# The opening of an attention and FFN kernel: one norm, the positions, two memsets and some products of identities are set elsewhere

### What is the reference?

```python
x = x + xattn(layernorm(x), ctx, ctx, W_q, W_k, W_v, W_o, pos_q, pos_k, mask)
x = x + ffn(layernorm(x), W_exp, b_exp, up_weights, up_bias, down_weights, W_con, b_con, down_bias)

def xattn(query, keys, values, ...):
    Q, K, V = query @ W_q.T, keys @ W_k.T, values @ W_v.T          # 16 heads of 16
    scores = Q K^T / 4 - slope[h] * (query_pos - key_pos)
    scores = where(mask == 0, -inf, scores)
    m = max(scores); e = exp(scores - m)
    return (e / (1 + sum(e))) @ V @ W_o.T

def ffn(x, ...):
    h = butterfly(x @ W_exp + b_exp, up_weights)
    h = butterfly(gelu(h + up_bias), down_weights)
    return h @ W_con + b_con + down_bias
```

### Which lines change?

Loads (SyncE): group 1's x is loaded behind the second of the four attention weights; the store of the first groups' positions moves from the first opening step to the second, behind the store of group 0's key parts and ahead of the stack loads. GpSimd: the two memsets of ones for the values' tiles leave the place right behind the first norm; the even tile's stands behind the low part of the context, the odd one's at the start of the second opening step. Group 1's norm (statistics, reciprocal root, application) moves on VectorE and GpSimd from the second opening step into the first. The split of the positions is cut in two: the first half ends the first opening step, the second half and the split of the fourth weight stand behind group 0's key rests. ScalarE waits for one memset where it waited for two. TensorE starts with 24 products of the bf16 identity (128x128 by 128x512), written to banks that are written anew before anything reads them.

```diff
--- before.py
+++ after.py
@@ -65,6 +65,7 @@
 LAG = 2
 UP_TMP, DOWN_TMP = 4, 2
 STACK_DMAS = 8
+WARM_UP = 24
 
 
 FACTOR_AT = [HC * (2 ** (k + 1) - 2) for k in range(BLOCK_STAGES)]
@@ -534,7 +535,7 @@
                 def step(butterfly, maxima, attend, project, value):
                     if attend:
                         move_max(attend, GB - 1)
-                    if project and project.start + 1 < G and (attend or not maxima):
+                    if project and project.start + 1 < G and (attend or value and not maxima):
                         load_x(project.n + 1, (project.start + 1) % 2)
                     if project and project.start == 0:
                         sp.dma_start(all_masks.rearrange("p b n -> p (b n)"), masks).then_inc(all_masks_in, 16)
@@ -548,6 +549,10 @@
                         sp.dma_start(wet[:], w_exp_t).then_inc(wet_in, 16)
                     if value:
                         store_parts(value, (2, 3))
+                    if value and value.start == 0:
+
+                        sp.wait_ge(pos_split, 1)
+                        store_positions(0, 2)
                     if maxima:
                         move_max(maxima, 0)
                     if maxima and not attend:
@@ -569,10 +574,6 @@
                         for half in range(2):
                             wait_apart(sp, ctx_split[half], g.n + 1)
                         load_ctx(g.n + 1)
-                    if project and project.start == 0:
-
-                        sp.wait_ge(pos_split, 1)
-                        store_positions(0, 2)
                     if g:
 
                         for half in range(2):
@@ -596,6 +597,8 @@
                     sp.dma_start(wa[:, w], w_attn[:, w]).then_inc(wa_in[w], 16)
                     if w == 0:
                         load_ctx(0)
+                    if w == 1:
+                        load_x(1, 1)
                 sp.dma_start(posi[:], pos).then_inc(pos_in, 16)
                 for t, src in ((slope, slopes), (outb, out_bias)):
                     sp.dma_start(t[:], src).then_inc(pos_in, 16)
@@ -660,8 +663,10 @@
                     keys_ahead = value and not attend
                     if keys_ahead:
                         third_parts(value, (2, 3))
-                    if project and not maxima:
+                    if project and not value:
                         norm_rstd(pool, project.n)
+                    if value and value.start == 0:
+                        nc.gpsimd.memset(values[1][:], 1.0).then_inc(ones_ready, 1)
                     for u in range(GB):
                         for i in ((0, 1), (2, 3), (4, 5), (6, 7))[u]:
                             mix_pool(butterfly, maxima, i)
@@ -676,14 +681,14 @@
                     mix_pool(butterfly, maxima, 2 * GB)
                     if butterfly == "products":
                         norm_rstd(pool, G)
-                    if project and project.start == 0:
-                        for r in range(2):
-                            nc.gpsimd.memset(values[r][:], 1.0).then_inc(ones_ready, 1)
                     if project:
 
                         wait_apart(pool, ctx_high, 2 * project.n + 1)
                         nc.gpsimd.tensor_tensor(cl[:, 0], ctx_raw[:, 0], ch[:, 0].bitcast(F32), ALU.subtract)\
                             .then_inc(ctx_split[0], 1)
+                        if project.start == 0:
+                            nc.gpsimd.memset(values[0][:], 1.0).then_inc(ones_ready, 1)
+                            norm_rstd(pool, 1)
                         third_parts(project, (0, 1))
 
                 opening(step)
@@ -804,7 +809,7 @@
                         take_blocks(0)
                     if value:
                         if value.start < 2:
-                            act.wait_ge(ones_ready, 2)
+                            act.wait_ge(ones_ready, value.start + 1)
                         take_values(value, 0)
                     if value and butterfly != "up blocks":
                         take_values(value, 1)
@@ -914,7 +919,7 @@
                     nc.vector.tensor_tensor(w_low_part[w][:], wa[:, w], w_high_part[w][:].bitcast(F32), ALU.subtract)\
                         .then_inc(w_split, 1)
 
-                def split_positions():
+                def positions_high():
 
                     dve.wait_ge(pos_in, 48)
                     for side in range(2):
@@ -924,17 +929,23 @@
                     nc.vector.tensor_copy(posp[:, :, 0], posf[:]).then_inc(pos_hi, 1)
                     dve.wait_ge(pos_hi, 1)
                     nc.vector.tensor_tensor(posr[:], posf[:], posp[:, :, 0], ALU.subtract).then_inc(pos_rest, 1)
+
+                def positions_low():
+
                     dve.wait_ge(pos_rest, 1)
                     nc.vector.tensor_copy(posp[:, :, 1], posr[:]).then_inc(pos_mid, 1)
                     dve.wait_ge(pos_mid, 1)
+                    nc.vector.tensor_tensor(posp[:, :, 2], posr[:], posp[:, :, 1], ALU.subtract).then_inc(pos_split, 1)
                     nc.vector.tensor_tensor(bias_sum[:], outb[:, 0], outb[:, 1], ALU.add).then_inc(bias_ready, 1)
-                    nc.vector.tensor_tensor(posp[:, :, 2], posr[:], posp[:, :, 1], ALU.subtract).then_inc(pos_split, 1)
 
                 def step(butterfly, maxima, attend, project, value):
                     keys_ahead = value and not attend
                     if keys_ahead:
                         for n in (2, 3):
                             make_rest(value, n)
+                    if keys_ahead and not maxima:
+                        positions_low()
+                        split_weight(3)
                     if keys_ahead and maxima:
                         dve.wait_ge(masked_full, 1)
                         nc.vector.tensor_reduce(most_masked[:], TURN[0:GB, :], AX_X, ALU.max).then_inc(most_found, 1)
@@ -943,7 +954,7 @@
                     for i in range(2 * GB):
                         if maxima:
                             reduce_max(maxima, i)
-                        if project and not maxima and i == 1:
+                        if project and not value and i == 1:
                             norm_apply(dve, project.n, project.n)
                         if value and i in (1, 2) and not keys_ahead:
                             make_rest(value, i + 1)
@@ -953,7 +964,7 @@
                             dve.wait_ge(x_in[project.start % 2], 16 * (round_of(project) + 1))
                         if project and maxima and i < 2:
                             norm_stats(project.n, range(2 * i, 2 * i + 2))
-                        if project and i == (2 if maxima else 0):
+                        if project and i == (2 if maxima else 0) and (maxima or not value):
                             if not maxima:
                                 norm_stats(project.n, range(GB))
                             norm_measure(dve, project.n)
@@ -1001,7 +1012,9 @@
                         nc.vector.tensor_tensor(cl[:, 1], ctx_raw[:, 1], ch[:, 1].bitcast(F32), ALU.subtract)\
                             .then_inc(ctx_split[1], 1)
                         if project.start == 0:
-                            split_positions()
+                            dve.wait_ge(x_in[1], 16)
+                            norm_stats(1, range(GB))
+                            norm_measure(dve, 1)
                         if project.start == 1:
                             dve.wait_ge(all_masks_in, 16)
                             for n in range(2):
@@ -1010,8 +1023,9 @@
                         for n in range(2):
                             make_rest(project, n)
                         if project.start == 0:
+                            norm_apply(dve, 1, 1)
                             split_weight(2)
-                            split_weight(3)
+                            positions_high()
                     if attend:
                         for c in range(2):
                             bank_is_full(dve, 1, "output", attend, c)
@@ -1268,6 +1282,10 @@
                             if butterfly == "up blocks" and c == 0:
                                 exp_blocks(attend, 3)
 
+                for _ in range(WARM_UP):
+                    nc.tensor.matmul(SLOT[1][:, 0, :].rearrange("p (h n) -> p h n", n=P), ident_bf[:, :],
+                                     ident_bf[:, None, :].to_broadcast([P, 4, P]), start=True, stop=True)
+
                 opening(partial(step, True))
 
                 step(True, None, *groups(0))
```

### What does the profiler show before the change?

How to read it: one execution, slowest core, us unless ns; L and a number is a source line. 1 busy time by engine, 2 the same in 40 slices (tenths; PEclk the granted TensorE clock), 3 DMA queues, 4 the chain that set the end, 5 groups by cost and what they waited for, 6 DMA issues and landing times. The chain is left out here.

```text
span 508.1 us, 11114 instructions
## 1 busy us (share of the span) xinstructions
PE 457.7 (90%) x4208; PEld 386.3 (76%) x4208; DVE 314.9 (62%) x644; ACT 286.6 (56%) x533; POOL 185.8 (37%) x323
## 2 busy tenths in 40 slices
PE   0849869999999999998988796999999999999996
PEld 0646647978878797886866565899999999998995
DVE  5857749686896968679397354435455464446342
ACT  2433246677776877766595653555645455555451
POOL 4244325177585867734085320203031120303010
PEclk9978979999999999999997998999999999999999
DMA  8789797978759494868800000001101010101011
GB/s 252 254 250 238 231 225 237 273 225 219 219 173 242 135 243 140 219 198 280 229 5 5 0 3 3 1 1 41 41 0 41 0 41 0 41 0 41 1 41 43
DMA packets 28927, 61.36 MB, mean 121 GB/s; under 512 B 5090, under 2 KB 22242, under 8 KB 25314
## 3 DMA queue, kind: packets, MB, share of 16 engines
q1 hardware_dynamic: 28884, 60.77, 41.7%
HBM read 42.80 MB, written 17.56 MB: 119 GB/s over the span
## 5 line engine op out<-in xcount | busy, mean ns | idle before, releaser
L1379 PEld LDWEIGHTS psum<-attend_mem,attend_mem 128*128 128x128 f32 x768 | 97.9, 191 | 3.3
L1379 PE MATMUL psum<-attend_mem,attend_mem 128*128 128x256 f32 x768 | 100.2, 283 | 0.0
L1333 DVE TENSOR_TENSOR attend_mem<-odd_stack_mem,attend_mem 128x512 fp32r<-128x512 f32 x64 | 48.3, 755 | 83.3 <-ACT attend_mem L1319 83.3
L1367 PE MATMUL psum<-project_mem,value_mem 128*128 128x512 f32 x384 | 96.3, 392 | 1.4 <-PEq L473 1.4
L1318 ACT ACTIVATE odd_stack_mem<-psum,hid_bias 128x512 f32<-128x512 f32 x64 | 44.1, 690 | 86.7 <-PE psum L1367 85.2
L847 DVE TENSOR_REDUCE neg_max<-psum 128x4 f32<-128x512 f32 x128 | 81.3, 679 | 16.8 <-PE psum L1046 16.3
L1367 PEld LDWEIGHTS psum<-project_mem,value_mem 128*128 128x128 f32 x384 | 69.0, 189 | 13.8 <-issue 1.6
L1299 POOL TENSOR_TENSOR odd_stack_mem<-x_all,bias_sum 128x1024 f32<-128x1024 f32 x8 | 19.2, 2400 | 155.1 <-DMA out_x<-odd_stack_mem 134.4
L700 ACT ACTIVATE exps_mem<-psum 128x512 f32<-128x512 f32 x128 | 69.0, 594 | 5.7 <-PE psum L1046 5.7
L628 POOL TENSOR_TENSOR project_mem<-project_mem,project_mem 128x512 bf16<-128x512 f32 x32 | 37.6, 1186 | 29.8 <-ACT project_mem L740 29.8
L1046 PE MATMUL psum<-odd_stack_mem,odd_stack_mem 102*128 102x128 bf16 (+1 forms) x512 | 42.5, 223 | 6.3 <-DMA odd_stack_mem<-pos_scr 3.1
(11 more groups left out here) (113 smaller groups left out, 756.0 us busy)
## 6 DMA issues: line engine op xcount, KB each, us to landing
part_scr<-project_mem SPq DMA_DIRECT2D x32, 384.0 KB, 4.0
attend_mem<-part_scr SPq DMA_DIRECT2D x16, 384.0 KB
odd_stack_mem<-part_scr SPq DMA_DIRECT2D x16, 384.0 KB
x_all<-in_x SPq DMA_DIRECT2D x8, 512.0 KB, 4.6
project_mem<-in_ctx_t SPq DMA_DIRECT2D x8, 512.0 KB, 6.3
attend_mem<-part_scr SPq DMA_DIRECT2D x16, 256.0 KB
odd_stack_mem<-part_scr SPq DMA_DIRECT2D x16, 256.0 KB
out_x<-odd_stack_mem SPq DMA_DIRECT2D x8, 512.0 KB, 2.8
```

Source lines behind the costliest of these rows:

```text
L1333: nc.vector.tensor_tensor(gl[:, buf], gf[:, buf], gh[:, buf].bitcast(F32), ALU.subtract)\
L1367: last = nc.tensor.matmul(HB[c % HID_BUFS], w[:, k, cols], t[:, k, :], start=(n == 0), stop=(n == 5))
L1379: last = nc.tensor.matmul(Y[b // 2][:, (b % 2) * DM:(b % 2 + 1) * DM], t[:, c % HID_BUFS, tok], w[:, c, :], start=(c == 0 and i == 0 and b ...
```

### What were the times without the change?

| | |
|---|---|
| median of 3 runs | 505.62 us (505.28 to 510.02) |
| profiled execution, its time | 509.96 us |
| profiled execution, its span | 508.1 us |
| mean granted TensorE clock | 0.968 |
| TensorE busy | 457.7 us, 90% |
| VectorE busy | 314.9 us, 62% |
| ScalarE busy | 286.6 us, 56% |
| GpSimd busy | 185.8 us, 37% |

### What was expected?

TensorE, busy 90% of the span, was taken as the bound, so only its waits and slow clock could yield time. Of 8 us gained before the first scores, 4.6 counted: 505.6 - 4.6 = 501.0 us, range 498.0 to 504.5.

### Faster or slower?

| | before | after |
|---|---|---|
| median | 505.55 us | 510.59 us |
| range of 20 runs each | 504.37 to 510.02 | 507.68 to 514.13 |
| profiled execution, time / span | 509.96 / 508.1 us | 508.20 / 506.4 us |
| mean granted clock, that execution | 0.968 | 0.970 |

The account below looks back on a forecast made before the run.

Parts of the forecast that it names:

- strongest adverse case: Opening: positions' store lands late behind masks and x, first stacks come 2 us later, TensorE idles, clock falls; about 508 us.
- The first norm loses GpSimd's memsets beside it: Opening, first normalisation: 3.83 us beside the memsets, 1.38 later; moving them starts the first transposes about 2.4 us earlier.
- The products of identities keep TensorE warm: Opening, first query products: 24 products keep TensorE busy until then, saving about 2.4 us for each of two groups.
- The second group's wait of 4.91 us for its normalised x goes: Opening, second group's transposes: their 4.91 us wait for the normalised x disappears.
- The three gains make 8 us: Opening: memsets, warm engine and removed wait together bring TensorE to the first scores, at 46.12 us, some 8 us earlier.
- The start of the stacks' loads hardly moves: Opening, loads from 32.75 us: start nearly unchanged, as VectorE still makes key rests and the positions' store stands directly ahead.
- The first half of the stacks is there at about 41 us: Opening, stack loads: about 3 MB at 260 GB/s, some 12 us; first half at about 41 us, scores about 5 us earlier.

### Why was the prediction wrong?

The prediction was 501.0 us, 498.0 to 504.5, a gain of 4.6 us; measured was 510.59 us, a loss of 0.9%. Its strongest adverse case, in which the late store of the positions holds up the first stacks by 2 us and the time is 508 us, is what happened in the opening, but not by the way it named. The store was not late behind masks and x: the positions were ready on VectorE only at 30.69 us, and SyncE was issuing the key parts until 32.10.

The main cause of the loss, and the only one shown, is that the loads of the first group's query and key stacks start at 34.92 us where they started at 32.75; it accounts for the 2.2 us that the opening lost, about half of the whole. It is shown from both sides. The kernel before with one added wait, so that these loads start at 35.06 us, took 509.38 us (ratio 1.0051, 1.0018 to 1.0085), and its second group's scores start 2.9 us later; the changed kernel with the first three of these loads put ahead of the wait for the positions' store, so that they start at 33.11 us, took 507.24 us (ratio 1.0003, 0.9970 to 1.0036), and its second group's scores start 1.1 us sooner than in the changed kernel. An earlier start than before is worth little: with the memsets moved alone the loads start 1.6 us sooner and those scores 0.3 us. The way to the end: the last load of the first stacks is issued by 42.08 us before and by 45.07 us after; the scores of the second half of the heads wait for it (2.71 us of idle TensorE, at 52.90 us instead of 51.52); right behind that idle stretch TensorE's clock is cut (in the kernel before it is 1.00 over the same 50 to 58 us); the maxima's rows, which SyncE sends ahead of the second group's stacks, come 2.1 us later (55.22 us instead of 53.14); and the second group's scores start at 72.35 us instead of 70.12. Windows of the changed kernel for the cut, the granted clock being the third number from the right:

```profile
50.00:54.00 4.00, 1.29 (x10) 0.71 (x8) 2.98 (x10) 0.00 (x0) 2.63 (x10) 0.88 1.02 293
54.00:58.00 4.00, 4.00 (x31) 2.58 (x30) 3.77 (x9) 0.52 (x2) 0.73 (x4) 0.69 1.00 353
```

Point by point:

- The first norm loses GpSimd's memsets beside it and the first transposes come 2.4 us earlier. Right: 1.37 us instead of 3.83, transposes at 9.23 instead of 12.37 us. But with the memsets moved alone the kernel took 505.86 us (ratio 0.9997): the time did not move, and one of the memsets now met the second group's norm, which took 2.83 us instead of 1.38. The Trainium skill, SBUF — State Buffer, Who interferes with whom, says that VectorE's `tensor_scalar` can take a port pair that it shares with GpSimd, and that the one which comes second waits for the whole instruction; 3.83 us beside the memsets against 1.37 us agrees.
- The products of identities keep TensorE warm and save 2.4 us for each of two groups. Wrong: the first twelve query products took 5.46 us again in both groups. TensorE stood idle for 3.28 us ahead of the first (ScalarE had first to take the third and fourth weights, whose loads now stand behind the second group's x) and for 5.85 us ahead of the second. The products did speed up the first transposes (1.09 us, 1.94 without them), ahead of that first gap. In the kernel with the positions put back TensorE idled 1.73 us ahead of the second group's query products, and they took 3.01 us. The granted clock was 0.50 from 14 to 18 us and from 34 to 38 us:

```profile
14.00:18.00 4.00, 4.00 (x10) 3.04 (x10) 3.47 (x10) 0.60 (x1) 3.29 (x4) 0.50 0.87 324
...
34.00:38.00 4.00, 4.00 (x10) 3.17 (x11) 3.94 (x4) 0.60 (x1) 0.68 (x1) 0.50 0.54 159
```

  The Trainium skill, TensorE: Matmul & The Clock Gate, What's actually happening, says that the reduced rate is the default and activity releases it; the trace agrees, with 0.50 behind either gap. The products on their own, in the old order, gave 504.14 us (ratio 0.9938, 0.9903 to 0.9972), but not by this way: the first twelve query products still took 5.13 and 5.33 us.
- The second group's wait of 4.91 us for its normalised x goes. It moved: the transposes start 5.3 us earlier, but the split of the transposed x on VectorE now stands behind the last positions, the sum of the biases and the fourth weight's split, and TensorE waited 5.85 us for it. The first query products of the second group start at 33.93 us instead of 35.83.
- The three gains make 8 us. They add up to 12.1 (2.4, twice 2.4, and 4.91), and the prediction says nothing of the difference. TensorE was through with its work ahead of the first scores 2.1 us earlier (the last eight products before them start at 42.16 us instead of 44.30), waited 1.68 us for the stacks, and started the scores 0.4 us earlier.
- The start of the stacks' loads hardly moves. This is the step that turned the sign: it moved by +2.2 us, of which 1.8 are the wait for the positions' store: with the first three loads ahead of that wait they start at 33.11 us. The norm and the positions were both treated as free on VectorE. The norm ahead of the key rests took 3.08 us beside GpSimd's third parts, and the last positions 2.06 instead of 1.22 us beside the next ones. With the positions alone put back where they were, the loads still start at 34.04 us, as the key parts are then stored at 31.54 us instead of 28.37, and the kernel took 507.52 us (ratio 1.0025, 0.9984 to 1.0065).
- The first half of the stacks is there at about 41 us and the scores start 5 us earlier. It came at 45.73 us, 10.8 us behind the start of its loads, the scores 0.4 us earlier. The estimate counted bytes at 260 GB/s from the old start, some 12 us for both halves, and took the arrival of the second half, which the next steps hang on, for a small correction. This is the term that left no room for a gain of 4.6 us even with the old start: in the five kernels in which TensorE waited for the second half, its scores start 17.7 to 18.3 us behind the start of the loads. From 32.75 us on that is 50.4 to 51.1 us by this estimate, at most 1.1 us before the 51.52 us at which these scores started in the kernel before.

What is shown and what stays open. The opening accounts for 2.2 us of some 4.4 (0.87% of 505.55). Part of the rest lies in a cut of the clock that falls in some executions and not in others. A cut near 272 to 298 us costs about 4 us: from the second group's scores to the first FFN product it is 242.1 to 243.0 us in the four profiles without it and 246.3 to 246.9 in the four with it. The times point to more executions with it after the change, though only profiled ones show it: 10 of the 20 lie over 511 us and the other ten have a median of 508.7; of the kernel before, 18 of 70 lie over 508 us and the others have a median of 505.6. Half of the executions instead of a quarter, at 4 us each, is about 1 us by this estimate. The lower groups alone are 3.1 us apart, so about 1 us more has no place yet. With the products alone none of 10 lay over 506.1 us, though their opening gains only 0.45 us (second group's scores at 69.67 us), about what the same opening differs by from one profile to the next (0.38 us at 44 us, with the order of work unchanged up to there). Why such a cut falls more or less often is open; no run isolated it. Whether the norm, put back alone, would bring the time back was not tried.

### What carries over to other kernels?

Work moved ahead on an engine that runs in order holds up what stands behind it unless the engine idles there: list what stands behind it, down to the store or load that the next stage waits for, and add what each instruction costs beside GpSimd. Before crediting an earlier product, find the last arrival that the stage needs; here it was the last of 16 loads, issued 10 us behind the first, and the microseconds gained on TensorE ahead of it were worth nothing. Warm-up products sped up only the products right behind them here; behind 3.28 us of idle TensorE nothing of them was left. And work on GpSimd that is moved away from one VectorE instruction can meet another: one of the memsets, moved from the first norm, met the second.

### What did the runs show of the hardware?

- In the kernel before the first twelve query products (from 15.77 us) took 5.46 us and the twelve key products behind them 3.06 us, with the same granted clock of 1.00 in the records. In the changed kernel, whose products of identities come first, the query products took 5.46 us at a recorded 0.50; with these left out they took 5.35 us at a recorded 1.00. The first stretch of a record can miss the reduced rate; the durations show it. Windows of the kernel before:

```profile
15.00:18.00 3.00, 2.23 (x5) 1.82 (x6) 2.66 (x4) 0.98 (x2) 1.28 (x1) 1.00 1.05 444
...
21.00:24.00 3.00, 3.00 (x13) 2.21 (x11) 3.00 (x5) 1.49 (x3) 0.19 (x1) 1.00 0.29 89
```

- A clock cut far from the change, about 4 us, comes and goes between executions of one kernel. Windows of the kernel before (272 to 288 us at 0.79) and of the changed one (1.00) show the same part of the program with and without it; two profiles must be compared by landmarks on either side.
- VectorE beside GpSimd, same instructions: the norm's four took 3.83 us beside two memsets, 2.83 beside one, 3.08 beside subtractions, and 1.37 or 1.38 us with neither; a subtraction of two SBUF tensors took 2.06 us beside GpSimd's subtractions and 1.22 alone. GpSimd's own subtractions took 3.56 us beside it and 2.37 in the kernel before.
